# A selective scan in two halves with dA partly in PSUM, and attention products moved, in a two-layer network on one core

**Profile.** How to read it: one execution, slowest core, us unless ns; L and a number is a source line. 1 busy time by engine, 2 the same in 40 slices (tenths; PEclk the granted TensorE clock), 3 DMA queues, 4 the chain that set the end, 5 groups by cost and what they waited for, 6 DMA issues and landing times.

```text
span 2670.2 us, 31636 instructions
## 1 busy us (share of the span) xinstructions
PE 2114.7 (79%) x10047; PEld 1337.9 (50%) x10052; DVE 1688.9 (63%) x1812; ACT 1060.1 (40%) x1847; POOL 1117.6 (42%) x797
## 2 busy tenths in 40 slices
PE   3677896667898576897567898994988879888886
PEld 1223462223463233463223466443877778777875
DVE  7995465995455996464996463612665556555654
ACT  3332463332353432363332363002554445444553
POOL 2440260450251351160451160375655556555555
PEclk7788798788688777798788798996998999998998
DMA  4000000000000000000000003014988889888876
GB/s 177 0 0 1 9 2 2 0 0 0 8 1 2 0 0 1 11 2 2 0 0 1 0 2 115 21 40 127 243 221 202 215 207 231 213 209 206 226 205 141
DMA packets 68945, 203.06 MB, mean 76 GB/s; under 512 B 11697, under 2 KB 12209, under 8 KB 68194
## 3 DMA queue, kind: packets, MB, share of 16 engines
q0 software_dynamic: 38464, 82.96, 16.0%
q1 hardware_dynamic: 30370, 118.69, 12.7%
HBM read 150.50 MB, written 51.12 MB: 76 GB/s over the span
## 4 chain that ended last, share of the span: by engine, by line
PE 26%; issue 24%; DVE 21%; DMA 17%; POOL 8%; ACT 2%; POOLq 1%; DVEq 0%; ACTq 0%; SPq 0%
DMA out<-region,aidx 15%; DVE arena L1244 15%; PE ps L920 5%; PE ps L895 5%; POOL listd L501 3%; PE ps L948 3%; PE ps L977 2%; POOL out L537 2%; DMA region<-Hd,gidx 2%; PE ps L1057 1%; PE ps L951 1%; PE ps L852 1%; POOL aidx L531 1%; PE ps L830 1%; PE ps L779 1%
## 5 line engine op out<-in xcount | busy, mean ns | idle before, releaser
L483 POOL TENSOR_TENSOR arena<-arena,Cr 128x2048 f32<-128x2048 f32 (+1 forms) x64 | 276.1, 4313 | 518.3 <-DVE arena L1244 518.3
L812 PE MATMUL ps<-arena,ident 128*128 128x512 f32 x512 | 329.8, 802 | 170.9 <-POOL arena L483 146.5
L489 POOL TENSOR_TENSOR arena<-arena,prob_scale 128x992 f32<-128x992 f32 x128 | 235.0, 1840 | 522.0 <-DVE prob_scale L1361 522.0
L1244 DVE TENSOR_TENSOR_SCAN arena<-arena 128x2048 f32<-128x2048 f32 x64 | 407.2, 6362 | 0.0
L1057 PE MATMUL ps<-wgup,GTp 128*128 128x384 f32 x1896 | 352.6, 341 | 4.2 <-DVE GTp L1518 4.2
L1057 PEld LDWEIGHTS ps<-wgup,GTp 128*128 128x128 f32 x1896 | 329.2, 190 | 4.8 <-DVE GTp L1518 4.8
L537 POOL DMA_INDIRECT out<-region,aidx x158 | 282.0, 1785 | 109.8 <-POOL aidx L531 59.1
L812 PEld LDWEIGHTS ps<-arena,ident 128*128 128x128 f32 x512 | 125.1, 257 | 349.6 <-POOL arena L483 174.5
L1057 PE MATMUL ps<-wdnp,aTp 96*128 96x512 f32 x948 | 263.7, 432 | 1.6 <-DVE aTp L1531 1.6
L1348 DVE TENSOR_REDUCE nm<-ps 128x2 f32<-128x992 f32 x128 | 151.9, 1189 | 130.3 <-PE ps L895 130.3
L1057 PEld LDWEIGHTS ps<-wdnp,aTp 96*128 96x128 f32 x948 | 192.6, 210 | 41.9 <-DVE aTp L1531 1.9
(11 more groups left out here) (249 smaller groups left out, 3348.7 us busy)
## 6 DMA issues: line engine op xcount, KB each, us to landing
region<-in_w_gu SPq DMA_DIRECT2D x79, 768.0 KB, 6.5
region<-in_w_dn SPq DMA_DIRECT2D x79, 384.0 KB, 4.6
Hd<-arena SPq DMA_DIRECT2D x16, 256.0 KB, 5.8
out<-X SPq DMA_DIRECT2D x16, 256.0 KB, 2.0
X<-in_x SPq DMA_DIRECT2D x1, 3072.0 KB
region<-Hd,gidx POOLq DMA_INDIRECT x158, 5.4
out<-region,aidx POOLq DMA_INDIRECT x158
ctx<-in_ctxT SPq DMA_DIRECT2D x4, 512.0 KB, 3.6
```

The costliest lines, as they stand in the source:

```text
L483: pool.tensor_tensor(hs[n % 3][:, e:], hs[n % 3][:, e:], Cr[:, n % 2, :].unsqueeze(1).to_broadcast([P, KT - e, L]), ALU.mult).then_inc(hc_ ...
L489: pool.tensor_tensor(Pr[:, s, :, 0:MAIN], Pr[:, s, :, 0:MAIN], escale[:, s, :].unsqueeze(2).to_broadcast([P, 2, MAIN]), ALU.mult)\
L812: i = pe.matmul(ps[:, e, :], ident[:, :], hs[n % 3][:, e], start=(n == 0), stop=(n == DS - 1))
L1244: dve.tensor_tensor_scan(flat(hs[n % 3]), flat(dA[n % 2]), flat(dBu[n % 2]), 0.0, ALU.mult, ALU.add).then_inc(scan_done.sem, 1)
```

**Timings so far.**

| what | value |
|---|---|
| median of 3 runs | 2675.55 us |
| profiled execution, its time and its span | 2671.96 us, 2670.2 us |
| busy: PE, DVE, ACT, POOL | 79%, 63%, 40%, 42% |
| scan of the first batch, 66 to 208 us | PE 97.17, DVE 140.20, ACT 49.54, POOL 66.39 us busy; granted clock 0.78 |
| from the first scores to the loop, 293 to 313 us | PE 15.11, DVE 9.57, ACT 7.66 us busy; granted clock 0.65 |
| loop of scores, 313 to 420 us | PE 105.12 us busy; granted clock 0.92 |
| spreads of B and C of one state (100.17 to 101.37 us) | 4 matmuls, 1.2 us |
| share of the span in the chain that ended last: the scan's line, L1244 | 15% |

**Reference program.**

```python
# layer 0: e = 512 channels, n = 16 states, l = 512 steps; u, B, C and delta come from the context
for each step l:
    dA = exp(delta[..., None] * A)                        # (b, e, n)
    state = state * dA + (delta * u)[..., None] * B[:, None, :]
    y = einsum('ben,bn->be', state, C)
y = (y + D * u) * silu(z)                                 # z is layernorm(x)
...
# layer 1: q from layernorm(x), k and v from 496 context tokens, k_dca and v_dca from the last 16
ctx = softmax(q k / sqrt(32)) v
ctx_dca = softmax(q k_dca / sqrt(32)) v_dca
out = (ctx + ctx_dca) @ Wo + bo
```

**Modification.** The scan of a state is two instructions of 128x1024. The first reads dA from PSUM banks 6 and 7, where ScalarE now writes it for the first two channel tiles; the second reads dA from SBUF as before. B has one bank (4) and C one bank (5) in place of two each. In TensorE's order the spreads of later states stand one state further ahead, and in front of each spread of C but the first stand 4 bf16 products of 128x512 whose result is overwritten. VectorE no longer takes half of the product with C for the first state; for the last two states it takes half and all of it. The sums of y are handed over by tile. In the attention the product of the repeated DCA values stands before the Q projection, the V products 2 and 3 lie in quarters between the row broadcasts, and the DCA scores stand before the third score product.

```diff
@@ -61,7 +61,8 @@
 NVEC = _at
 
 
-ENDS, HALF = (0, DS - 2, DS - 1), 2
+HALF = 2
+FILLERS = 4
 DCA_TURN = 2
 K_THEN_Q = [4, 5, 6, 7, 0, 1, 2, 3]
 
@@ -191,7 +192,7 @@
     ternT = arena[:, 3].bitcast(BF16)[:, 0:2].rearrange("p a (t l) -> p (a t) l", l=L)
     xnT = arena[:, 1]
     qk = arena[:, 2:4].rearrange("p a t l -> p (a t) l")
-    sq = arena[:, 4:6].rearrange("p a t l -> p (a t) l")
+    sq = arena[:, 7:9].rearrange("p a t l -> p (a t) l")
     Vn = arena[:, 6]
     Pr = arena[:, 0:2].rearrange("p a (s q) l -> p (a s) q l", s=2)
     PT = arena[:, 7:10].rearrange("p a (s q) l -> p (a s) q l", s=2)
...
@@ -476,12 +481,12 @@
                 pool.tensor_tensor(by_head(W), by_head(W), wsum[:, at:at + kt * H].unsqueeze(2).to_broadcast([P, kt * H, HD]),
                                    ALU.subtract).then_inc(centred_ready, 1)
             with pool.Fori(0, B) as b:
-                for n in range(DS):
+                for n in range(DS - 1):
                     pool.wait_ge(c_sb.sem, c_sb.at(b, n + 1))
                     pool.wait_ge(scan_done.sem, scan_done.at(b, n + 1))
-                    e = HALF if n in ENDS else 0
-                    pool.tensor_tensor(hs[n % 3][:, e:], hs[n % 3][:, e:],
-                                       Cr[:, n % 2, :].unsqueeze(1).to_broadcast([P, KT - e, L]),
+                    e = HALF if n == DS - 2 else KT
+                    pool.tensor_tensor(hs[n % 3][:, :e], hs[n % 3][:, :e],
+                                       Cr[:, n % 2, :].unsqueeze(1).to_broadcast([P, e, L]),
                                        ALU.mult).then_inc(hc_ready.sem, 1)
                 for it in range(NIT):
                     s = it % 4
@@ -588,19 +593,25 @@
                 act.activation(sp_ln, sp_exp, ACT.Ln, bias=1.0).then_inc(sp_ready.sem, 1)
                 load_table(ACT.Exp)
                 act.wait_ge(delta_ready.sem, delta_ready.at(b, 1))
+                act.wait_ge(dAp_zero.sem, dAp_zero.at(b, 1))
                 for n in range(DS):
+                    if n >= 1:
+                        act.wait_ge(scan_half.sem, scan_half.at(b, n))
+                    for e in range(HALF):
+                        i = act.activation(ps[:, 6 + e, 1:L], delta[:, e, 1:L], ACT.Exp,
+                                           scale=negA[:, e * DS + n:e * DS + n + 1])
+                    i.then_inc(dAp_ready.sem, 1)
                     if n >= 2:
                         act.wait_ge(scan_done.sem, scan_done.at(b, n - 1))
-                    for e in range(KT):
+                    for e in range(HALF, KT):
                         i = act.activation(dA[n % 2][:, e, 1:L], delta[:, e, 1:L], ACT.Exp,
                                            scale=negA[:, e * DS + n:e * DS + n + 1])
                     i.then_inc(dA_ready.sem, 1)
-                    act.wait_ge(c_ready.sem, c_ready.at(b, n + 1))
-                    if n >= 2:
-                        act.wait_ge(hc_ready.sem, hc_ready.at(b, n - 1))
-                    if n - 2 in ENDS:
-                        act.wait_ge(hc_half.sem, hc_half.at(b, ENDS.index(n - 2) + 1))
-                    act.activation(Cr[:, n % 2, :], ps[:, 6 + n % 2, :], ACT.Copy).then_inc(c_sb.sem, 1)
+                    if n < DS - 1:
+                        act.wait_ge(c_ready.sem, c_ready.at(b, n + 1))
+                        if n >= 2:
+                            act.wait_ge(hc_ready.sem, hc_ready.at(b, n - 1))
+                        act.activation(Cr[:, n % 2, :], ps[:, 5, :], ACT.Copy).then_inc(c_sb.sem, 1)
                 ln_root(b, 0)
                 load_table(ACT.Silu)
                 act.wait_ge(ln_coef.sem, ln_coef.at(b, 1))
...
@@ -661,12 +672,12 @@
                     i.then_inc(p_raw.sem, 1)
 
                 values(2, 4)
+                values(3, 5)
                 exps(0)
                 exps(1)
-                values(3, 5)
-                exps(2)
                 act.wait_ge(sd_used.sem, sd_used.at(b, 1))
                 act.activation(Pd, Pd, ACT.Exp).then_inc(pd_exp.sem, 1)
+                exps(2)
                 for it in range(NIT):
                     act.wait_ge(t_ready.sem, t_ready.at(b, it + 1))
                     if it >= 6:
@@ -779,38 +790,46 @@
                     i = pe.matmul(ps[:, e, :], Wdt[:, e * P:(e + 1) * P], XD[0:DR, :], start=True, stop=True)
                 i.then_inc(dt_ready.sem, 1)
 
-                def spread(n, part, ready, used, bank):
-                    if n >= 2:
-                        pe.wait_ge(used.sem, used.at(b, n - 1))
+                def spread(n, part, ready, bank):
                     row = identr[0:DR + 2 * DS, part + n:part + n + 1].to_broadcast([DR + 2 * DS, P])
-                    pe.matmul(ps[:, bank + n % 2, :], row, XDr[:, 0, :], start=True, stop=False)
-                    pe.matmul(ps[:, bank + n % 2, :], row, XDr[:, 1, :], start=False, stop=True).then_inc(ready.sem, 1)
+                    pe.matmul(ps[:, bank, :], row, XDr[:, 0, :], start=True, stop=False)
+                    pe.matmul(ps[:, bank, :], row, XDr[:, 1, :], start=False, stop=True).then_inc(ready.sem, 1)
 
                 def spread_b(n):
-                    spread(n, DR, b_ready, b_used, 4)
+                    if n >= 1:
+                        pe.wait_ge(b_used.sem, b_used.at(b, n))
+                    spread(n, DR, b_ready, 4)
 
                 def spread_c(n):
-                    spread(n, DR + DS, c_ready, c_sb, 6)
+                    if n >= 1:
+                        pe.wait_ge(c_sb.sem, c_sb.at(b, n))
+                        for _ in range(FILLERS):
+                            pe.matmul(ps[:, 5, :], identb[:, :], W3[:, 0, 0, :], start=True, stop=True)
+                    spread(n, DR + DS, c_ready, 5)
 
                 pe.wait_ge(xdr_ready.sem, xdr_ready.at(b, 1))
                 spread_b(0)
+                spread_c(0)
                 spread_b(1)
-                spread_c(0)
+                spread_c(1)
                 spread_b(2)
                 for n in range(DS):
                     if n + 3 < DS:
                         spread_b(n + 3)
-                    if n + 1 < DS:
-                        spread_c(n + 1)
-                    if n not in ENDS:
+                    if n + 2 < DS:
+                        spread_c(n + 2)
+                    if n < DS - 1:
                         pe.wait_ge(hc_ready.sem, hc_ready.at(b, n + 1))
                     for e in range(KT):
-                        if n in ENDS and e == 0:
-                            pe.wait_ge(hc_half.sem, hc_half.at(b, ENDS.index(n) + 1))
-                        if n in ENDS and e == HALF:
-                            pe.wait_ge(hc_ready.sem, hc_ready.at(b, n + 1))
+                        if n == DS - 2 and e == HALF:
+                            pe.wait_ge(hc_tail.sem, hc_tail.at(b, 1))
+                        if n == DS - 1 and e % HALF == 0:
+                            pe.wait_ge(hc_tail.sem, hc_tail.at(b, 2 + e // HALF))
                         i = pe.matmul(ps[:, e, :], ident[:, :], hs[n % 3][:, e], start=(n == 0), stop=(n == DS - 1))
-                    i.then_inc(hc_used.sem, 1)
+                        if n == DS - 1:
+                            i.then_inc(ysum_ready.sem, 1)
+                    if n < DS - 1:
+                        i.then_inc(hc_used.sem, 1)
                 for e in range(KT):
                     pe.wait_ge(yz_ready.sem, yz_ready.at(b, e + 1))
                     for l in range(LT):
@@ -846,6 +865,12 @@
                     for k in range(KT):
                         i = pe.transpose(ps[:, 4 + t, k * P:(k + 1) * P], xn[:, t, k * P:(k + 1) * P], ident[:, :])
                     i.then_inc(xT_ready.sem, 1)
+                pe.wait_ge(crep_ready.sem, crep_ready.at(b, 1))
+                pe.wait_ge(qc_ready.sem, qc_ready.at(b, 1))
+                for k in range(KC):
+                    i = pe.matmul(ps[:, 0, :], ctxrep[:, k].rearrange("p g d -> p (g d)"), Wvd[:, k, :],
+                                  start=(k == 0), stop=(k == KC - 1))
+                i.then_inc(vrep_ready.sem, 1)
                 pe.wait_ge(xT_sb.sem, xT_sb.at(b, LT))
                 for e in range(KT):
                     for k in range(KT):
@@ -858,19 +883,17 @@
                     i = pe.matmul(ps[0:32, 4, :], headvar[:, i8, :], sq[:, i8], start=(n == 0), stop=(n == 7))
                 i.then_inc(var_ready.sem, 1)
                 pe.wait_ge(qc_ready.sem, qc_ready.at(b, 8))
-                pe.wait_ge(crep_ready.sem, crep_ready.at(b, 1))
-                def values(j, bank):
+
+                def value_half(j, bank, k):
                     n = P if j < LT - 1 else MAIN - 3 * P
+                    i = pe.matmul(ps[0:n, bank, :], ctx[:, k, j * P:j * P + n], Wv[:, k, :], start=(k == 0), stop=(k == KC - 1))
+                    if k == KC - 1:
+                        i.then_inc(v_ready.sem, 1)
+
+                pe.wait_ge(qc_ready.sem, qc_ready.at(b, 3))
+                for j in range(2):
```

(75 more changed lines are left out.)

**Predicted.** The prediction took VectorE to set the pace of the scan, with TensorE following. From 2675 us it took 100 for the scan and 25 for the attention, giving 2550 us, 8 times in 10 between 2520 and 2595.

**Effect.** The kernel now needs 3.1% less time.

The changed kernel took 2581.88 us (median of 5 runs, 2567.24 to 2709.86) against 2675.55 us before: the medians are 93.67 us apart. Two of its runs, 2685.77 us (the profiled one) and 2709.86, are slow ones and are left out of the ratio, which is 0.9685 with a 95% interval of 0.9629 to 0.9741. It is faster by about 3.1%, or 84 us (0.0315 x 2675.55). The profile shown here is that of a second execution of the same kernel, 2555.60 us; the first one is drawn on where that is said.

A forecast was written before the change was run, and what follows sets the result against it.

The forecast's parts named there:

- 100 us were forecast for the scan: Scan over 4 batches: about 105 us saved by shorter steps, less a first step starting about 1.5 us later.
- 25 us less for the attention: Attention before the score loop: 8 to 10 us less and 3 to 4 us more, so 6 us per batch.
- 13 steps at 2.05 us each: Scan: each step falls from 8.95 to about 6.9 us, over 13 steps and 4 batches about 105 us.
- the term for the ends of the scan: End of each batch's scan: stays about as long as it was, so no gain is counted there.
- 1.5 us for a later first scan: Start of the scan: the first step starts about 1.5 us later, since B now has one bank.
- 6.2 of 6.9 us per step: TensorE in the scan: its work per step stays under VectorE's step, with two steps of slack for short clock dips.
- its three terms: TensorE per scan step: 3.70 us of sums at full clock, 1.2 us of spreads, about 1 us of bf16 fillers.
- the bf16 fillers against a low clock: TensorE in the scan: fillers of about 1 us per step and shorter gaps speak against a clock staying at 1.2 GHz.
- 8 to 10 us a batch that were forecast: Attention before the score loop: less time from the V product going into gaps and the DCA scores starting earlier.
- the DCA scores would start before the clock falls: Attention before the score loop: DCA scores, 7.09 us before, start some 4 us earlier, ahead of the clock's fall.
- 3 to 4 were forecast: Attention: us more for the repeated-value product ahead of the Q projection and V halves between the row broadcasts.
- The forecast way to the other side: Scan: clock stays at 1.2 GHz, TensorE takes about 11.5 us per step, kernel near 2790 us; slower by over 2%: 0.02.

**Why the prediction was right on the outcome and wrong on the attention.**

The forecast was 2550 us, within 2520 to 2595; the kernel took 2581.88 us against 2675.55 before. The two parts of its sum were both off, in opposite senses, and that the total fell inside the range is in part luck: 100 us were forecast for the scan, where the traces show 130, and 25 us less for the attention, where its part of the change cost about 45.

**The scan: right mechanism, undersized.** The main cause of the gain is that the first half of each scan now reads dA from PSUM and runs beside GpSimd's product with C. A step fell from 8.95 to 6.78 us, and the scan of a batch from 136.5 to 103.9 us: 4 x 32.6 = 130 us. With both halves of dA in SBUF, and all else of the change kept, the first half took 4.45 us in place of 2.28, the step 8.93 us, the scan 136.0 us, and the kernel 2674.31 us; on the same chip the whole change took 2569.41 us and the kernel before 2657.36. With the scan's part of the change alone the kernel took 2524.60 us, 133 us less than before. The Trainium skill says in "SBUF — State Buffer", section "Who interferes with whom", that a VectorE instruction with two SBUF inputs contends with a GpSimd instruction that reads SBUF. The trace agrees: the stalled half lost 2.17 us, nearly the 2.30 us of GpSimd's work left when it started.

The prediction had 100 us. It counted 13 steps at 2.05 us each, 26.7 us per batch; the trace before has 12 steps of 8.95 us, and each became shorter by 2.17, 26 us per batch, so that term was right. What it had wrong is the term for the ends of the scan, which it took to stay about as long: there the traces show 6.5 us less per batch. The last step fell from 7.89 to 4.38 us and the last scan from 6.58 to 4.66, and the first step from 7.86 to 6.78; the half products with C that VectorE did in the first step and the last one (1.23 us each) no longer stand between scans. Its 1.5 us for a later first scan fits in size: that phase grew by 1.3 to 2.2 us a batch. Whether the single bank for B is the cause was not tried.

**TensorE kept pace, but not thanks to the fillers.** The prediction put TensorE's work at 6.2 of 6.9 us per step (its three terms, 3.70, 1.2 and about 1, give 5.9) and counted on the bf16 fillers against a low clock. At full clock the sums took 3.70 us as before and the step stayed with VectorE. Without the fillers the clock in the scan was 0.84 in two batches of four, where it was 0.89 to 0.93 with them, and the scan still took 103.9 us in every batch. The slack was there, the fillers were not needed for it.

**The attention: this step failed.** The prediction counted on 25 us less in all. The moves cost about 45 us: the whole change took 2569.41 us and the scan's part alone 2524.60 us on one chip. Three terms, read in the trace of 2555.60 us:

- From the first maxima to the first turn 21.8 us were won over the four batches (16.4 to 17.0 us became 10.5 to 11.9), less than the 8 to 10 us a batch that were forecast. The step that failed is that the DCA scores would start before the clock falls. They took 7.06 us in two batches and 5.74 and 5.92 in the others, against 7.09 before. In the kernels whose clock held through the broadcasts they took 7.06 us in all eight batches, so the earlier fall is not the only reason. TensorE waits for VectorE right ahead of them, 1.62 us in batch 1 with the repeat product back in its gap; whether that wait does it was not tried.
- Ahead of the Q projection 12.6 us were lost, and from the first broadcast to the first maxima 13.1, together 6.4 a batch where 3 to 4 were forecast.
- The loop of scores, which the prediction did not look at, ran at a clock of 0.56 in one batch of four and took 144.9 us there in place of about 96: 34.8 us more over the four batches than in the trace before, whose slowest loop took 110.8.

**What lets the clock fall.** The product of the repeated DCA values had filled TensorE's wait for the reciprocal. Moved ahead of the Q projection, it left 1.68 us idle ahead of the row broadcasts. In two batches of four the clock then fell to 1.2 GHz, the V quarters took 2.08 us a pair in place of 1.12, and first broadcast to first maxima took 17.3 us in place of 11.9. Over all four traces of kernels with this idle time, that stretch took 16.7 to 17.4 us in 14 of 16 batches. With the product back in the gap, and the V quarters and early DCA scores kept, the kernel took 2505.57 us, 64 us less than the whole change on the same chip (43 us less than the mean of its two fastest runs), with 12 us in that stretch in every batch and no loop over 97.0 us. With the product left where the change put it, and the idle time filled by bf16 products of no use, the stretch took 12 us as well, and the kernel 2524.44 us against 2653.15 us before on its chip. That singles out the idle time for the broadcasts. It is not the only way to a fall: the kernel before had no idle time there, and yet a clock of 0.66 in that stretch in batch 1. In the loop the link is by association: without the idle time no loop took over 110.8 us in 16 batches of four traces (the kernel before, the scan's part alone, and the two above), while the kernels with it had 5 loops of 140 to 145 us in 16 batches of four traces. Four traces are too few to call 5 in 16 a rate. Two batches of the changed kernel had the same 1.68 us idle and kept the clock, so the idle time makes the fall likely and not certain.

**What the moves are worth with the clock held.** With the product back in its gap, all phases ahead of the experts took 1461.9 us in the trace, and 1470.6 us with the scan's part alone: about 9 us less, where 25 were forecast. In the measured times the two can't be told apart (2505.57 us, and 2524.60 with its two fastest runs at 2499.76 and 2511.28). So even without the loss, this term was too large.

The forecast way to the other side, a scan bound by TensorE at 1.2 GHz, did not come. What came near it in kind was the low clock in the attention, which nobody was watching.

**What to carry to other kernels.**

Where VectorE and GpSimd work side by side and the VectorE instruction has two SBUF inputs, put one input in PSUM for just the part that overlaps: half the buffer was enough here, worth 2.17 us of 8.95 per step in this kernel. Before moving TensorE's work out of a gap, ask what the gap does to the clock behind it, also in the stages that come later: 1.68 us of idle time were followed by 5 us more in the very stretch behind them. Fillers for the clock should be tried alone, at the place where the idle time is: 8 per batch in the attention took those 5 us away, while taking out the 4 per step in the scan cost nothing that could be measured.

**What was not expected of the hardware.**

- TensorE stayed at 1.2 GHz through work without gaps: in the loop of batch 3 it was busy 143.14 of 144.80 us at a granted clock of 0.56, while the same loop in batch 1 rose to 0.89. What brings it back in one batch and not in the other was not tried.
- The same kernel falls into different patterns from run to run: the 144.9 us loop came in batches 0 and 2 in one trace of the changed kernel and in batch 3 in another. In the first of these the time from the last output product to the end was also 1094.7 us in place of 1028.0; what made that difference stays open.
- A half scan with an operand in PSUM took 2.28 us and one from SBUF 2.27: reading dA from PSUM cost this scan nothing.
